# Two-layer cross-attention block: order of the first loads, statistics and batch preparations changed

### What is the reference?

```python
x = x + _L0_xattn_ref(_layernorm(x, axis=-1), ctx_1024, ctx_1024, L0_xattn_Wq, L0_xattn_bq, L0_xattn_Wk, L0_xattn_bk, ...)
x = x + _L0_ffn_ref(_layernorm(x, axis=-1), L0_ffn_W_up, L0_ffn_W_down, L0_ffn_W_q, L0_ffn_keys, ...)
x = x + _L1_xattn_ref(_layernorm(x, axis=-1), ctx_1024, ctx_1024, L1_xattn_Wq, L1_xattn_Wk, L1_xattn_Wv)
x = x + _L1_ffn_ref(_layernorm(x, axis=-1), L1_ffn_ln_gamma, L1_ffn_ln_beta, L1_ffn_gate_w, L1_ffn_w1, L1_ffn_w2)

def _L0_xattn_ref(queries, keys, values, Wq, bq, Wk, bk, Wv, bv, Wo, bo):
    Q, K, V = _heads(queries @ Wq.T + bq), _heads(keys @ Wk.T + bk), _heads(values @ Wv.T + bv)
    scores = jnp.einsum('bhqd,bhkd->bhqk', Q, K) / math.sqrt(D_K)
    time_bias = -0.1 * jnp.abs(t[None, :] - t[:, None])
    attn = jax.nn.softmax(scores + time_bias[None, None], axis=-1)
    out = jnp.einsum('bhqk,bhkd->bhqd', attn, V)
    ...
    return out @ Wo.T + bo
```

### What was edited?

SyncE sends x of batches 1 and 2 before the first row writes, and x of batch 3 after the context of batch 1. The query stacks of the second group of batch 0 are sent by SyncE, not ScalarE. Statistics of batches 1 and 2 are taken together at step -4, with one square root at step -3; those of batch 3 at step 4, with its inverse root by Newton rounds on VectorE in steps 5 to 8. Batch 0's value projections come one step earlier, half of each between two score tiles, and one filler product (`keep_busy`) is issued in each of steps -4 to -1. Batches 2 and 3 of layer 0 are prepared in the order `PREPARE`, their stacks sent one step earlier, and their normalisation and the addition of the output bias are done at earlier steps. The job `gb` moves from step 10 to 13.

```diff
--- before.py
+++ after.py
@@ -129,7 +129,7 @@
 ROUTE = {25: ("gt", 0), 26: ("gt", 1), 27: ("gl", 0), 31: ("rk", 0)}
 FIRST = (("xt", 0), ("xt", 1), ("k", 0), ("k", 1), ("q", 0))
 
-START = {-7: ("q", 1), -5: ("v", 0), -4: ("v", 1), 8: ("wr", 0), 9: ("wr", 1), 10: ("gb", 0)}
+START = {-7: ("q", 1), -6: ("v", 0), -5: ("v", 1), 8: ("wr", 0), 9: ("wr", 1), 13: ("gb", 0)}
 
 SPLIT_OUT = (8, 15, 20, 27, 32, 39, 44, 51)
 LOAD_RAW = (15, 16, 22, 28, 34, 40)
@@ -139,9 +139,8 @@
 
 
 PREPARE_1 = {-16: ("k", 0), -15: ("k", 1), -14: ("xt", 0), -13: ("xt", 1), -12: ("q", 0), -11: ("q", 1), -10: ("v", 0), -9: ("v", 1)}
-PREPARE_2 = {-21: ("k", 0), -20: ("k", 1), -17: ("xt", 0), -16: ("xt", 1), -15: ("q", 0), -14: ("q", 1), -12: ("v", 0), -11: ("v", 1)}
-PREPARED = ((None, PREPARE_1, PREPARE_2, PREPARE_2), (None, PREPARE_SECOND, PREPARE, PREPARE))
-STACKS = ((None, 10, 11, 11), (None, 10, 12, 12))
+PREPARED = ((None, PREPARE_1, PREPARE, PREPARE), (None, PREPARE_SECOND, PREPARE, PREPARE))
+STACKS = (None, 10, 12, 12)
 NEXT_CTX = ((2, -9), (-LEAD, -9))
 
 
@@ -548,8 +547,8 @@
                         prepare = PREPARED[L][b]
                         if b and u - 1 in prepare and prepare[u - 1][0] in "kq":
                             write_rows(L, b, *prepare[u - 1])
-                        if b and u + STACKS[L][b] in (0, 4, 8, 12):
-                            load_stacks(L, b, (u + STACKS[L][b]) // 4)
+                        if b and u + STACKS[b] in (0, 4, 8, 12):
+                            load_stacks(L, b, (u + STACKS[b]) // 4)
                         if b + 2 < B and u == NEXT_CTX[L][b]:
                             load_ctx(L, b + 2)
 
@@ -564,20 +563,22 @@
             for dst in (sk, sq):
                 for s in range(2):
                     const_rows(sp, 0, s, dst)
-            sp.dma_start(x_tok[:, 1], tokens(a["x"][1])).then_inc(s_x[1], 16)
+            for b in (1, 2):
+                sp.dma_start(x_tok[:, b], tokens(a["x"][b])).then_inc(s_x[b], 16)
             for s in range(2):
                 write_rows(0, 0, "k", s)
             sp.wait_ge(s_dk, 64)
             for s in range(2):
                 stack(0, 0, 1, s, sk)
-            sp.wait_ge(s_ld[1], 64)
+            sp.wait_ge(s_dw, rows_out(1))
+            for s in range(2):
+                stack(0, 0, 1, s, sq)
             load_max(0, 0, 0)
             for g in range(2, NG):
                 for s in range(2):
                     stack(0, 0, g, s, sk)
-            for b in range(2, B):
-                sp.dma_start(x_tok[:, b], tokens(a["x"][b])).then_inc(s_x[b], 16)
             load_ctx(0, 1)
+            sp.dma_start(x_tok[:, 3], tokens(a["x"][3])).then_inc(s_x[3], 16)
             for dst, src in ((st_wq, a["w_ret"].rearrange("(a n) d -> n a d", n=RD)), (st_keys, a["keys"].rearrange("n h p k -> n (h p k)"))):
                 sp.dma_start(dst, src).then_inc(s_wr, 16)
             sp.dma_start(st_sel, a["c_sel"]).then_inc(s_selin, 16)
@@ -666,7 +667,7 @@
                 if L:
                     pool.wait_ge(s_r2, min(b, 2) + 1)
                 else:
-                    pool.wait_ge(s_rstd, min(b, 2) + 1)
+                    pool.wait_ge(s_rstd, 2 + b // 3)
                 if L and b == 1:
                     pool.wait_ge(s_yu, NTL)
                 else:
@@ -748,11 +749,11 @@
                     bias_out()
                 if U == 20:
                     add_bo(0)
-                if U in (9, 14):
-                    norm(0, 2, range(0, 2) if U == 9 else range(2, 4))
-                if U in (21, 26):
-                    norm(0, 3, range(0, 2) if U == 21 else range(2, 4))
-                if U == 33:
+                if U in (4, 9):
+                    norm(0, 2, range(0, 2) if U == 4 else range(2, 4))
+                if U in (14, 21):
+                    norm(0, 3, range(0, 2) if U == 14 else range(2, 4))
+                if U == 26:
                     add_bo(1)
                 if U in (45, 46):
                     add_bo(U - 43)
@@ -955,11 +956,9 @@
                         for s in range(2):
                             first_query_rows(s)
                     if L == 0 and U == -3:
-                        for g in range(1, NG):
+                        for g in range(2, NG):
                             first_stacks(g)
-                        sqrt(1, sd[:, 1, :], mv[:, 1, :, 1])
-                    if L == 0 and U == 0:
-                        sqrt(2, sd[:, 2:B, :], mv[:, 2:B, :, 1])
+                        sqrt(1, sd[:, 1:3, :], mv[:, 1:3, :, 1])
                         act.wait_ge(s_ci, 16 * NCI)
                         act.activation(near[:], st_dist, ACT.Exp, scale=-BIAS).then_inc(s_nr, 1)
                     if U >= 5 and U % 4 == 1 and U - 5 < LASTU:
@@ -1010,7 +1009,7 @@
 
             def first_stacks(g):
 
-                if g == 1:
+                if g == 2:
                     act.wait_ge(s_dw, rows_out(1))
                 for i in range(2):
                     src = rows[0, 0, i].rearrange("l (i e) t -> (l i) e t", e=NPAIR)
@@ -1374,11 +1373,18 @@
                         scores_by_key(L, U, 0)
                     for job in scores[0:1]:
                         score(L, job)
+                    ahead = L == 0 and U < 0
+                    for job in extras:
+                        if ahead and job.kind == "v":
+                            extra(L, job, 0)
                     for job in scores[1:2]:
                         score(L, job)
                     for job in extras:
-                        extra(L, job, 0)
+                        if not (ahead and job.kind == "v"):
+                            extra(L, job, 0)
                         extra(L, job, 1)
+                    if ahead and U >= -4:
+                        keep_busy(1)
                     if keys:
                         scores_by_key(L, U, 1)
                     for job in scores[2:]:
@@ -1667,16 +1673,19 @@
                 own_wait(dve.tensor_scalar(dst.bitcast(U32), into.bitcast(U32), 1, None, ALU.logical_shift_right))
                 return dve.tensor_scalar(dst.bitcast(U32), dst.bitcast(U32), -1.0, float(SEED), ALU.mult, ALU.add)
 
-            def inverse_root(dst, var):
+            def root_round(dst):
                 n = dst.shape[-1]
                 shifted, half = root[:, 0, 0:n], root[:, 1, 0:n]
-                own_wait(root_seed(dst, var, shifted))
+                own_wait(dve.scalar_tensor_tensor(out=half, in0=dst, scalar=-0.5, in1=dst, op0=ALU.mult, op1=ALU.mult))
+                own_wait(dve.tensor_tensor(half, shifted, half, ALU.mult))
+                return dve.scalar_tensor_tensor(out=dst, in0=half, scalar=1.5, in1=dst, op0=ALU.add, op1=ALU.mult)
+
+            def inverse_root(dst, var):
+                own_wait(root_seed(dst, var, root[:, 0, 0:dst.shape[-1]]))
                 for i in range(NEWTON):
                     if i:
                         own_wait(ins)
-                    own_wait(dve.scalar_tensor_tensor(out=half, in0=dst, scalar=-0.5, in1=dst, op0=ALU.mult, op1=ALU.mult))
-                    own_wait(dve.tensor_tensor(half, shifted, half, ALU.mult))
-                    ins = dve.scalar_tensor_tensor(out=dst, in0=half, scalar=1.5, in1=dst, op0=ALU.add, op1=ALU.mult)
+                    ins = root_round(dst)
                 return ins
 
             def empty(L, job):
@@ -1736,16 +1745,21 @@
                             empty(L, job)
                     if L and U == 1:
                         rstd2_seed(2, 4)
-                    if L == 0 and U in (-4, -2, -1):
-                        batch_stats({-4: 1, -2: 2, -1: 3}[U])
-                        if U != -2:
-                            dve.sem_inc(s_lnv, 1)
+                    if L == 0 and U == -4:
+                        batch_stats(1)
+                        batch_stats(2)
+                        dve.sem_inc(s_lnv, 1)
                     if L == 0 and U == -3:
                         dve.wait_ge(s_lnd, 2)
-                        dve.reciprocal(rstd[:, 1, :], sd[:, 1, :]).then_inc(s_rstd, 1)
-                    if L == 0 and U == 0:
-                        dve.wait_ge(s_lnd, 3)
-                        dve.reciprocal(rstd[:, 2:B, :], sd[:, 2:B, :]).then_inc(s_rstd, 1)
+                        dve.reciprocal(rstd[:, 1:3, :], sd[:, 1:3, :]).then_inc(s_rstd, 1)
+                    if L == 0 and U == 4:
+                        batch_stats(3)
+                    if L == 0 and U == 5:
+                        own_wait(root_seed(rstd[:, 3, :], mv[:, 3, :, 1], root[:, 0, 0:TT]))
+                    if L == 0 and 6 <= U < 6 + NEWTON:
+                        own_wait(root_round(rstd[:, 3, :]))
+                        if U == 5 + NEWTON:
+                            dve.sem_inc(s_rstd, 1)
                     b, part = divmod(U - 26, NU)
                     if L == 0 and 0 <= b < 3 and part in (0, 1):
                         if part == 0:
```

### What does the profiler show before the change?

One profiled execution on the slowest core, in us unless ns is written; L12 is line 12 of the kernel. 1 busy time (PEld: TensorE's weight loads), 2 busy tenths in 40 slices (PEclk: granted clock), 3 DMA queues, 4 the chain that ended last, 5 costly groups with the idle time before them and its releaser, 6 DMA issues.

```text
span 1218.5 us, 16977 instructions
## 1 busy us (share of the span) xinstructions
PE 1063.1 (87%) x5494; PEld 660.5 (54%) x5494; DVE 793.9 (65%) x1991; ACT 642.8 (53%) x858; POOL 482.7 (40%) x508
## 2 busy tenths in 40 slices
PE   8699998989677899998899778999899898799991
PEld 3334343434355777787777554333334334588881
DVE  6666676686488777877877334778777845244443
ACT  2166555566527667767667422565555561255550
POOL 3147886696423244344443331212323333222220
PEclk9699998999979999999999986999998898899996
DMA  7756758566999300000002330465453327222226
GB/s 209 182 180 201 221 178 276 150 215 216 257 237 233 80 1 1 1 1 1 1 1 64 102 78 1 147 173 140 114 166 101 90 65 320 68 71 75 67 66 207
DMA packets 74763, 150.92 MB, mean 124 GB/s; under 512 B 7866, under 2 KB 44620, under 8 KB 73142
## 3 DMA queue, kind: packets, MB, share of 16 engines
q1 hardware_dynamic: 61558, 98.67, 31.1%
q0 software_dynamic: 10800, 47.63, 11.3%
q10 hardware_dynamic: 2320, 3.54, 1.1%
HBM read 73.10 MB, written 76.25 MB: 123 GB/s over the span
## 4 chain that ended last, share of the span: by engine, by line
PE 56%; DVE 24%; ACT 7%; issue 5%; POOL 4%; DMA 3%; SPq 1%; DVEq 0%; POOLq 0%; ACTq 0%
PE ps L1397 13%; PE ps L1305 8%; DVE negmax L1691 7%; PE ps L1272 5%; PE ps L1286 4%; PE ps L1248 4%; PE ps L1257 4%; PE ps L1499 3%; PE ps L1462 3%; PE ps L1476 3%; PE ps L1618 1%; DVE moe_w L2005 1%; PE ps L1314 1%; DVE hl L1696 1%; PE ps L1321 1%
## 5 line engine op out<-in xcount | busy, mean ns | idle before, releaser
L1691 DVE TENSOR_REDUCE negmax<-ps 128x1 f32<-128x512 f32 x512 | 321.8, 682 | 87.0 <-PE ps L1272 86.5
L984 ACT ACTIVATE pt<-ps 128x1024 f32<-128x1024 f32 x256 | 256.3, 1026 | 131.3 <-PE ps L1286 130.6
L1272 PE MATMUL ps<-sk,sq 56*128 56x512 f32 x512 | 163.8, 455 | 39.3 <-DVE negmax L1691 29.4
L1305 PE MATMUL ps<-pt,v_aug 128*32 128x512 f32 x1024 | 145.7, 632 | 1.2 <-POOL pt L726 0.8
L1286 PE MATMUL ps<-sq,sk 57*128 57x512 f32 x512 | 129.8, 495 | 5.9 <-DMA sq<-m_sb 3.7
L1272 PEld LDWEIGHTS ps<-sk,sq 56*128 56x128 f32 x512 | 74.5, 199 | 95.2 <-DVE negmax L1691 78.7
L726 POOL TENSOR_TENSOR pt<-pt,near 128x256 f32<-128x256 f32 x128 | 92.1, 728 | 77.1 <-ACT pt L984 76.6
L1286 PEld LDWEIGHTS ps<-sq,sk 57*128 57x128 f32 x512 | 51.2, 193 | 108.1 <-issue 73.8
L895 POOL DMA_INDIRECT expert_out<-yo,dest x39 | 38.2, 981 | 116.2 <-ACT yo L1172 101.6
L811 POOL TENSOR_TENSOR w_first<-w_first,moe_w 128x1024 f32<-128x1024 f32 x16 | 38.1, 2379 | 107.3 <-DVE pt L1997 106.3
L1462 PE MATMUL ps<-sel,hl 128*128 128x512 f32 x256 | 73.2, 418 | 6.8 <-DVE pt L1997 6.8
(11 more groups left out here) (302 smaller groups left out, 2037.1 us busy)
## 6 DMA issues: line engine op xcount, KB each, us to landing
expert_rows<-zero SPq DMA_DIRECT2D x3, 5586.0 KB, 57.9
expert_weights_split<-wst POOLq DMA_DIRECT2D x8, 2048.0 KB, 8.4
qk_rows<-hl SPq DMA_DIRECT2D x30, 512.0 KB, 5.7
sk<-qk_rows SPq DMA_DIRECT2D x62, 192.0 KB, 4.9
sq<-qk_rows SPq DMA_DIRECT2D x56, 192.0 KB, 4.6
moe_w<-in_w POOLq DMA_DIRECT2D x16, 512.0 KB, 7.0
wexp<-expert_weights_split POOLq DMA_DIRECT2D x16, 512.0 KB, 4.6
wexp<-expert_weights_split SPq DMA_DIRECT2D x4, 2048.0 KB, 17.0
```

Source lines behind the costliest of these rows:

```text
L984: act.activation(pt[:, 4 * (U % 2) + 2 * half:4 * (U % 2) + 2 * half + 2, :], ps[:, 2 + 2 * half:4 + 2 * half, :], ACT.Exp, scale=(BIAS, S ...
L1272: pe.matmul(ps[:, jbank(job), :], sq[r, pair, t * P:(t + 1) * P], sk[r, pair, :], start=True, stop=True).then_inc(s_job, 1)
L1305: ins = pe.matmul(ps[32 * j:32 * j + 32, OBANK, :], v_aug[:, b % 2, c, HG * g + j, :], pt[:, 4 * (U % 2) + j, :], start=(c == 0), stop=(c ...
L1691: dve.tensor_reduce(negmax[:, n % 2, col:col + 1], src, AX, ALU.max, negate=True).then_inc(s_jd, 1)
```

### How long did it take before?

| | |
|---|---|
| median of 3 runs | 1221.88 us |
| lowest, highest | 1218.49, 1224.4 us |
| the profiled execution, its own time | 1220.31 us |
| its span in the trace | 1218.5 us |
| busy: TensorE / VectorE / ScalarE / GpSimd | 1063.1 / 793.9 / 642.8 / 482.7 us |
| mean granted clock of TensorE | 0.93 |
| chain that ended last: TensorE / VectorE / ScalarE / DMA | 56% / 24% / 7% / 3% |

### Faster or slower?

Run time stayed within half a per cent, down by 0.46%.

| | before | changed |
|---|---|---|
| median | 1220.99 us (13 runs) | 1214.93 us (13 runs) |
| lowest, highest | 1216.26, 1224.4 us | 1210.42, 1219.49 us |
| ratio to before, 95% interval | | 0.9954 [0.9932, 0.9975] |
| span in the trace | 1218.5 us | 1213.0 us |

The ratio times 1220.99 us is a gain of 5.6 us, of which the interval allows 3.1 to 8.3. The forecast was 1213 us.

The account below looks back on a forecast made before the run. It took VectorE's chain of waits at layer 0's start, ahead of the first exponentials, as the bound. Terms of -8.1 + 0.9 + 1.6 - 2 + 1.5 - 2 = -8.1 us, plus -1 us for the order, gave 1213 us, range 1205 to 1221.

Parts of the forecast that it names:

- -8.1 us from the start, the statistics and the root together: Start of layer 0 and batch 3's steps 4 to 8: -8.1 + 0.9 + 1.6 - 2 + 1.5 - 2 = -8.1 us.
- Removing the wait for x of batch 2 and two sets of statistics, 8.1 us: Ahead of layer 0's first exponentials: VectorE's 4.49 us wait and 1.8 + 1.8 us of statistics go, 8.1 us removed.
- The statistics of batch 2 cost 0.9 us in their new place: Step -4, where VectorE has some waiting anyway: batch 2's statistics, moved there, give back about 0.9 us.
- Extra x traffic, 1.6 us: First row writes and stacks: 512 KB more go out while the DMA engines are full, giving back an estimated 1.6 us.
- The query stack 2 us earlier: Batch 0's second group: its query stack, awaited 2.10 us by TensorE, is sent before ScalarE's value copies finish, 2 us earlier.
- 2 us back from the clock: Key projection after the stall, 3.78 us against 1.93 us once the clock was up: shorter idling and fillers return 2 us.
- Statistics and root rounds of batch 3, 2.5 us of work and 1.5 us on the path: Steps 4 to 8: batch 3's statistics and root rounds cost VectorE about 2.5 us, 1.5 us of it on the path.
- The order of batches 2 and 3, -1 us, uncertain by 4: Max load that took 9.63 us to land: one 768 KB row write moves from ahead of it, -1 us, uncertain by 4.
- The feared collision four steps later: Step 36: the late max load meets a full queue; with delayed first stacks, all is given back, ending at 1229 us.

### Why the time was nearly as forecast, and the reasons were not

The forecast was 1213 us (1205 to 1221) from 1221.9 us, with 0.66 on a gain over 0.5%; measured were 1214.93 us and a ratio of 0.9954 [0.9932, 0.9975], a gain of 5.6 us, which is just within 0.5%. That the total lies near is in part luck. The forecast had -8.1 us from the start, the statistics and the root together and -1 us from the order of batches 2 and 3; the traces show -0.7 us and -4.1 us, two misses in opposite directions, and the kernel before had a median of 1220.99 us in these runs. The largest miss is the part ahead of the first scores by key, where nothing was gained, because the fillers (products of ones, issued only to keep TensorE busy) had no price in the sum.

An attention step, below, is the work on one block of keys for four heads; step 0 starts with the first scores by key, and layer 0 has steps 0 to 63.

**Main cause.** The lasting gain is the order of batches 2 and 3. In the traces steps 31 to 37 became 4.9 us shorter (35.5 to 30.6 us). The largest piece is step 31, 7.25 to 4.46 us: a 4 KB load of row maxima had been sent behind two key row writes of batch 3, of 768 KB each, and took 9.63 us to land, and TensorE idled 3.65 us for it; now the second of these writes goes behind it. With batch 3's preparation alone moved in the kernel before, steps 31 to 37 gained the same 4.9 us, step 16 lost 4.2 us, as GpSimd normalised there while TensorE waited, and the kernel came out at 0.9981 [0.9965, 0.9998]. With the changed start and the old order the load took 10.43 us and the kernel came out at 1.0076 [1.0045, 1.0106] of the one before: without the order the gain is gone. The order alone gave 0.9982 [0.9965, 1.0], that is 2.2 us of the 5.6 us, and 3.6 us at the last step of layer 0 in its trace. The changed start gained 4.5 us by step 4 in the profiled execution, and 3.8 us of this were given back in steps 5 to 8.

Point by point:

- *Removing the wait for x of batch 2 and two sets of statistics, 8.1 us.* The waits did go, but step 0 started at 55.34 us in both traces, so none of it was there. One step failed here: the fillers had no price in the sum. Three of them lie on the chain of waits, 1.06 us at the full clock and 2.00 + 2.00 us at the half clock, 5.1 us in all; without them step 0 started 5.2 us earlier. The statistics of batch 3 had stood behind the start of step 0 (at 57.07 us), so their 1.8 us could only come in steps 0 and 1.
- *The statistics of batch 2 cost 0.9 us in their new place, as VectorE waits there anyway.* The earlier query stack took that wait away, so they stand in the chain with 1.42 + 0.39 = 1.8 us, and those of batch 1 with some 1.7 us more, which had run inside that wait before.
- *Extra x traffic, 1.6 us.* Hardly seen. Ahead of step 0 the chain of the changed kernel holds one landing, of constant rows (9.40 us); the first scores by query start behind it at 22.95 us, and at 22.73 us before, 0.2 us later.
- *The query stack 2 us earlier.* TensorE's wait of 2.10 us for it is gone, but the scores that waited until 42.47 us started at 41.68 us, 0.8 us earlier; without the fillers they started at 40.42 us, 2.0 us earlier.
- *2 us back from the clock.* Undersized: steps 0 and 1 became 4.5 us shorter (14.7 to 10.2 us). The four-product key projection fell from 3.78 to 1.98 us and the next from 3.69 to 2.00 us, 3.5 us together. Without fillers they took 3.41 and 3.68 us, and the two steps 13.7 us, so 1.0 us of the 4.5 isn't the fillers'.
- *Statistics and root rounds of batch 3, 2.5 us of work and 1.5 us on the path.* Undersized: the time that they spend behind GpSimd wasn't in it. The twelve 128x4 instructions of the root took 7.4 us of VectorE, and steps 5 to 8 lost 3.8 us. Taking the root out gave back 3.70 us; putting twelve fills in its place gave back the same, so it isn't the number of instructions. Seven of the twelve began beside a running GpSimd instruction and ended 0.02 to 0.03 us behind it (2.28 us beside its 2.35 us product of 128x1024, 0.16 us alone). Row maxima read from PSUM ran beside such a product at 0.645 us each, fills weren't held, and neither were statistics with one SBUF input (1.39 us beside GpSimd, 1.40 us without). By the Trainium skill, GPSIMD Engine Reference, section 1. Specifications, GpSimd's SBUF interfaces are shared with VectorE, with contention for VectorE instructions that have two SBUF inputs or run in a 2-port mode. The trace agrees for the product of two SBUF tiles, held for 2.28 us, and for the statistics, fills and PSUM reads, which weren't held; the single-input scalar operation was held for 1.31 us, and no run here shows in which mode it ran.
- *The order of batches 2 and 3, -1 us, uncertain by 4.* The mechanism was named rightly (the row write goes away from ahead of the slow load of row maxima), the size was too small: -4.1 us from step 9 to 63 in the trace. Besides the 3.65 us of idle time, the stall had left TensorE with a mean clock of 0.51 from 201 to 205 us (1.00 after the change). The feared collision four steps later did not come: step 36 took 4.26 us, and 4.24 us before. What the forecast didn't have is step 10, 3.35 us longer, since the second half of batch 2's normalisation is issued one step ahead of its use; and step 15, 2.7 us shorter, where the kernel before had that wait.

Summed from the trace: -4.5 (steps 0 and 1) + 3.8 (steps 5 to 8) - 4.1 (steps 9 to 63) = -4.8 us at the end of layer 0's attention, and -0.6 us in the rest, without a cause shown.

**What stays open.** How much of the start's 4.5 us is typical. Three executions with the old start reached step 4 at 77.4, 77.7 and 79.5 us, four with the changed start and its fillers at 72.9, 80.0, 77.0 and 72.8 us: means of 78.2 and 75.7 us, so 2.5 us with a spread of 7 us. Open too is how the 3.4 us that the order alone doesn't bring are shared (the intervals of the two kernels overlap), and whether the fillers pay: the kernel without them measured 0.9977 [0.9961, 0.9993], which overlaps the changed kernel's. And why the changed start with the old order was up to 1.5% slower than its own fastest run in about half its runs: their mean granted clock was lower (0.918 to 0.927, against 0.931 to 0.940), but no trace is of such a run.

### What carries over to other kernels?

Price every instruction a change adds, a filler above all, at the clock of the stretch it stands in: a filler of 1.13 us at the full clock took 2.07 us at the half clock, and what it bought came steps later. Small VectorE instructions with two SBUF inputs weren't small beside a GpSimd instruction of 2 us (0.16 us became 2.28 us); place them where GpSimd is idle, and do the same with any other kind that the trace shows ending together with GpSimd's. Where bulk and critical transfers go out through one engine, look for the smallest load with the longest landing time: the step that waited for it became 2.8 us shorter when a large write went behind it, while the work on the start came to 0.7 us once the root rounds were paid.

### What did the runs show of the hardware?

Of twelve 128x4 VectorE instructions on SBUF five took 0.15 to 0.17 us, and seven, which began while GpSimd was in an instruction, took 0.34 to 2.28 us and ended 0.02 to 0.03 us behind GpSimd's. Fills of the same tile took 0.11 us each with their waits, and statistics of 128x256 elements, with one SBUF input, 1.39 us for four beside GpSimd and 1.40 us without.

Waits of TensorE went with a lower granted clock. Around 3.65 us of idle time that ended at 202.43 us its mean was 0.51 from 201 to 205 us, and with waits of 1.35 and 0.88 us near 107 us it was 0.68 from 104 to 113 us; in the kernel that lacks the wait it was 1.00 in the same stretch.

The granted clock of one program text differed between executions by much: a mean of 0.73 and 0.53 from 28 to 60 us with the same instructions up to there, and step 0 started at 55.3 or 59.2 us. By the Trainium skill, TensorE: Matmul & The Clock Gate, Part 1, the number of matmuls that run at the low clock at the start varies from run to run of one kernel. The traces agree that it varies, and they show a price of 3.8 us by step 0.
